# A decoder of six stages: mask load, bias matmuls, key clear and weight split moved to earlier places

## The diff under test

The narrow mask gets a semaphore of its own and is loaded right behind the narrow weights, before the second pair of x. The narrow bias matmul waits for the scaled weights alone; the addition of its result to the output bias moves from (0, 1) to (1, 0). The clear of the wide keys moves from (3, 0) to (0, 2). The weight split moves to (0, 3) for the queries and (1, 2) for the values, on ScalarE and GpSimd alike, with a semaphore for each load. The wide bias is no longer widened by VectorE: the matmul reads its column with a broadcast; the copy of the wide mask moves from (1, 2) to (2, 2). The spans for which some buffers are held change with it.

```diff
         self.xnT = sb("xnT", [C, 2, 2 * TOK], span=front)
         self.row_max = sb("row_max", [TOK, 4, 8])
 
-        self.scores = sb("scores", [TOK, 4, 8, TOK])
+        self.scores = sb("scores", [TOK, 4, 8, TOK], span=(4 * phase, last))
         self.probsT = sb("probsT", [TOK, 2, 8 * TOK])
         self.inv_sum = sb("inv_sum", [TOK, 2, HEADS])
         self.sumsT = sb("sumsT", [128, 2, 2 * TOK])
...
 
         self.w, self.cols, self.b_out = sb("w", [C, 4, C]), sb("cols", [C, 3]), sb("b_out", [TOK, C])
         self.k_bias = sb("k_bias", [C, QUADS])
-        setup = (min(4 * phase - 4, 9), max(0, 4 * phase))
+        setup = (min(4 * phase - 4, 9), max(1, 4 * phase))
         self.bv_wide, self.bo_wide = sb("bv_wide", [C, TOK], span=setup), sb("bo_wide", [TOK, C], span=setup)
         self.loaded, self.prepared, self.projected, self.b_out_ready = (
             core.sem(f"{name}_{what}") for what in ("loaded", "prepared", "projected", "b_out_ready"))
...
             self.line_psum, self.line_ready, self.line_stored, self.spread = (
                 core.sem(f"{name}_{what}") for what in ("line_psum", "line_ready", "line_stored", "spread"))
         else:
-            self.bias = sb("mask", [TOK, self.KL])
+            self.bias, self.mask_loaded = sb("mask", [TOK, self.KL]), core.sem(f"{name}_mask_loaded")
             if mask is not None:
                 self.mask_raw = sb("mask_raw", [TOK, self.KL], U8, setup)
         if not self.own:
...
         sync.dma_start(self.w[:, :, :], d["w"]).then_inc(self.weights_loaded, 16)
         sync.dma_start(self.cols[:, :], d["cols"]).then_inc(self.weights_loaded, 16)
 
+    def load_mask(self, sync):
+
+        sync.dma_start(self.bias[:, :], self.causal).then_inc(self.mask_loaded, 16)
+
     def setup_sync(self, sync):
         d = self.dram
-        sync.dma_start(self.bo_wide[:, :], d["b"].to_broadcast([TOK, C])).then_inc(self.loaded, 16)
         if self.relative is not None:
             sync.dma_start(self.table[:, :], self.relative["table"]).then_inc(self.loaded, 16)
             sync.dma_start(self.onehot[:, :], self.relative["onehot"]).then_inc(self.loaded, 16)
             self.loads = 5
+        elif self.mask is not None:
+            sync.dma_start(self.mask_raw[:, :], self.mask).then_inc(self.loaded, 16)
+            self.loads = 4
         else:
-            to, source = (self.bias, self.causal) if self.mask is None else (self.mask_raw, self.mask)
-            sync.dma_start(to[:, :], source).then_inc(self.loaded, 16)
-            self.loads = 2 if self.base == 0 else 4
+            self.loads = 1
+        sync.dma_start(self.bo_wide[:, :], d["b"].to_broadcast([TOK, C])).then_inc(self.loaded, 16)
 
     def spread_sync(self, sync):
 
...
         last.then_inc(self.scaled, 1)
 
     def setup_vector(self, dve):
-        dve.wait_ge(self.loaded, 16 * self.loads)
         if self.mask is not None:
+            dve.wait_ge(self.loaded, 16 * self.loads)
             dve.tensor_scalar(self.bias[:, :], self.mask_raw[:, :], 0, MASKED, ALU.not_equal, ALU.mult).then_inc(self.prepared, 1)
 
     def setup_tensor(self, pe):
 
         pe.wait_ge(self.scaled, 1)
-        pe.wait_ge(self.loaded, 16 * self.loads)
+        if self.relative is not None:
+            pe.wait_ge(self.loaded, 16 * self.loads)
         wait_all(pe, self.guards.get("setup", ()))
         pe.matmul(self.setup_psum[0], self.bv_wide[:, :], self.w[:, 3, :], start=True, stop=True).then_inc(
             self.projected, 1)
...
             elif self.mask is not None:
                 dve.wait_ge(self.prepared, 1)
             else:
-                dve.wait_ge(self.loaded, 16 * self.loads)
+                dve.wait_ge(self.mask_loaded, 16)
         if self.relative is not None:
             bias = self.bias[:, 8 * (chunk % 2):8 * (chunk % 2) + 8, :]
         else:
...
             return core.sbuf(f"{name}_{what}", shape, dt, (first, last))
 
         self.w_k = sb("w_k", [C, HEADS * DK], first=at - 5, last=at + 3)
-        self.w_hi = sb("w_hi", [C, 2, HEADS * DK], F32R, at - 2, at + 3)
-        self.w_lo = sb("w_lo", [C, 2, HEADS * DK], F32R, at - 2, at + 3)
+        self.w_hi = sb("w_hi", [C, 2, HEADS * DK], F32R, at - 4, at + 3)
+        self.w_lo = sb("w_lo", [C, 2, HEADS * DK], F32R, at - 4, at + 3)
         self.w_out = sb("w_out", [128, TILES, C], first=at - 5)
         self.cols, self.b_out = sb("cols", [128, 3, TILES], first=at - 5), sb("b_out", [TOK, C], first=at - 4)
         self.mask_bf = sb("mask_bf", [TOK, CTX], BF16, at - 4)
         self.raw = sb("w_raw", [C, 2, HEADS * DK], first=at - 5, last=at)
-        self.bv_wide = sb("bv_wide", [128, TILES, TOK], first=at - 4, last=at - 1)
         self.bo_wide = sb("bo_wide", [TOK, C], first=at - 5, last=at - 1)
         self.mask_raw = sb("mask_raw", [TOK, CTX], first=at - 5, last=at - 1)
-        self.k_wide = sb("k_wide", [128, 2, TILES, 2, 2, CTX], first=at - 1, last=at + 4)
+        self.k_wide = sb("k_wide", [128, 2, TILES, 2, 2, CTX], first=at - 5, last=at + 4)
         self.ctxT = sb("ctxT", [C, 2, 2, CTX], first=at - 1, last=at + 3)
         self.ctxT_hi = sb("ctxT_hi", [C, 2, 2, CTX], F32R, last=at + 3)
         self.ctxT_lo = sb("ctxT_lo", [C, 2, 2, CTX], F32R, last=at + 3)
...
         def sem(what):
             return core.sem(f"{name}_{what}")
 
-        self.raw_loaded, self.loaded, self.prepared, self.projected, self.rounded, self.lo_ready, self.b_out_ready = (
-            sem(what) for what in ("raw_loaded", "loaded", "prepared", "projected", "rounded", "lo_ready", "b_out_ready"))
+        self.raw_loaded = [sem("q_raw_loaded"), sem("v_raw_loaded")]
+        self.loaded, self.prepared, self.projected, self.rounded, self.lo_ready, self.b_out_ready = (
+            sem(what) for what in ("loaded", "prepared", "projected", "rounded", "lo_ready", "b_out_ready"))
         self.zeroed = sem("zeroed")
         self.ctx_loaded = [sem("ctx_loaded0"), sem("ctx_loaded1")]
         self.ctx_hi_ready, self.ctx_lo_ready, self.xnT_lo_ready = sem("ctx_hi_ready"), sem("ctx_lo_ready"), sem("xnT_lo_ready")
...
     def setup_sync(self, sync):
         d = self.dram
         for which, source in enumerate((d["wq"], d["wv"])):
-            sync.dma_start(self.raw[:, which, :], source).then_inc(self.raw_loaded, 16)
+            sync.dma_start(self.raw[:, which, :], source).then_inc(self.raw_loaded[which], 16)
         sync.dma_start(self.w_k[:, :], d["wk"]).then_inc(self.loaded, 16)
         sync.dma_start(self.w_out[:, :, :], d["wo"]).then_inc(self.loaded, 16)
         sync.dma_start(self.cols[:, :, :], d["cols"]).then_inc(self.loaded, 16)
...
         pool.memset(self.k_wide[:, :, :, :, :, :], 0.0).then_inc(self.zeroed, 1)
 
     def setup_scalar(self, act, which):
-        act.wait_ge(self.raw_loaded, 32)
+        act.wait_ge(self.raw_loaded[which], 16)
         act.copy(self.w_hi[:, which, :], self.raw[:, which, :]).then_inc(self.rounded, 1)
 
     def setup_vector(self, dve):
         dve.wait_ge(self.loaded, 16 * 5)
-        dve.tensor_copy(self.mask_bf[:, :], self.mask_raw[:, :])
-        dve.tensor_copy(self.bv_wide[:, :, :], self.cols[:, 2, :].unsqueeze(2).to_broadcast([128, self.TILES, TOK])
-                        ).then_inc(self.prepared, 1)
+        dve.tensor_copy(self.mask_bf[:, :], self.mask_raw[:, :]).then_inc(self.prepared, 1)
 
     def split_weights_gpsimd(self, pool, which):
         pool.wait_ge(self.rounded, which + 1)
...
 
     def setup_tensor(self, pe):
 
-        pe.wait_ge(self.prepared, 1)
+        pe.wait_ge(self.loaded, 16 * 5)
         wait_all(pe, self.guards["units"])
         for n in range(self.TILES):
-            last = pe.matmul(self.setup_psum, self.bv_wide[:, n, :], self.w_out[:, n, :],
+            last = pe.matmul(self.setup_psum, self.cols[:, 2, n:n + 1].to_broadcast([128, TOK]), self.w_out[:, n, :],
                              start=(n == 0), stop=(n == self.TILES - 1))
         last.then_inc(self.projected, 1)
 
...
             if r == 0:
                 wait_for(pe, self.kq_ready, p * 8 + 8)
                 if p == 0:
+                    pe.wait_ge(self.prepared, 1)
                     wait_all(pe, self.guards["scores"])
             for b in range(2):
 
...
                     core.load_pair(sync, d["x"], 0)
                     core.load_constants(sync, d["identity"], d["head_rows"])
                     self0.load_weights(sync)
+                    self0.load_mask(sync)
                     core.load_pair(sync, d["x"], 1)
                     self0.setup_sync(sync)
                     for pair in range(2, PAIRS):
...
                 for r in range(4):
                     if r == 0 and step + 1 < slots:
                         core.find_rstd(pool, step + 1)
-                    if (step, r) == (3, 0):
+                    if (step, r) == (0, 2):
                         cross0.setup_gpsimd(pool)
                     if (step, r) == (7, 0):
                         moe.setup_gpsimd(pool)
```

(13 more changed lines are left out.)

## The computation

```
layer 0: x += attn(norm(x))            16 heads of 8,  128 x 128 causal mask      "narrow", self0
         x += xattn(norm(x), ctx)      16 heads of 64, 77 keys, causal mask       "wide",   cross0
         x += experts(norm(x))         8 experts, two chosen                      moe
layer 1: x += attn(norm(x)), xattn(norm(x), ctx), columns(norm(x))
attn:    softmax(q k^T * scale + mask) v, then  @ W_out + b_out, with q, k, v = norm(x) @ W + b
```

## The kernel as it stood

| | |
|---|---|
| time, median of 3 runs | 435.76 us |
| profiled execution, own time | 440.46 us |
| its span on the slowest core (core 5) | 438.7 us |
| spans of the 8 cores | 429.5 to 438.7 us |
| TensorE busy | 86% of the span |
| VectorE busy | 72% |
| ScalarE busy | 51% |
| GpSimd busy | 45% |
| chain: TensorE, VectorE, issue, ScalarE, GpSimd | 60%, 20%, 9%, 5%, 3% |
| GpSimd busy, 48 to 57 us, core 5 | 9.00 of 9.00 us |
| TensorE busy, 48 to 57 us, core 5 | 5.42 of 9.00 us |

### Its profile

How to read it: one execution, slowest core, us unless ns; L and a number is a source line. 1 busy time by engine, 2 the same in 40 slices (tenths; PEclk the granted TensorE clock), 3 DMA queues, 4 the chain that set the end, 5 groups by cost and what they waited for, 6 DMA issues and landing times.

```text
span 438.7 us, 8832 instructions; the slowest of 8 cores (429.5 to 438.7 us)
## 1 busy us (share of the span) xinstructions
PE 376.9 (86%) x3329; PEld 305.7 (70%) x3329; DVE 317.4 (72%) x744; ACT 225.5 (51%) x377; POOL 198.2 (45%) x242
## 2 busy tenths in 40 slices
PE   2758886989999998979999997985998899978784
PEld 1335575668898986869999997863676677655464
DVE  2589837858786877875567675378999988872885
ACT  3359652463643565362222223225998888965431
POOL 3176895312311655230234422156667755743442
PEclk9969966999999999999898898897999999998999
DMA  5600000000370000040048730000000000000001
GB/s 106 200 0 2 2 1 0 1 8 1 114 184 1 0 2 2 1 64 2 17 90 97 87 86 0 1 1 0 9 9 2 9 10 1 1 2 0 1 12 39
DMA packets 13206, 12.83 MB, mean 29 GB/s; under 512 B 4219, under 2 KB 11563, under 8 KB 12780
## 3 DMA queue, kind: packets, MB, share of 16 engines
q1 hardware_dynamic: 13164, 12.26, 13.6%
HBM read 9.64 MB, written 2.62 MB: 28 GB/s over the span
## 4 chain that ended last, share of the span: by engine, by line
PE 60%; DVE 20%; issue 9%; ACT 5%; POOL 3%; DMA 2%; SPq 1%; POOLq 0%; DVEq 0%; ACTq 0%
PE banks L1365 7%; PE banks L425 7%; PE banks L414 4%; PE banks L1350 4%; PE banks L1351 4%; PE banks L1352 4%; PE banks L1043 3%; PE banks L441 3%; PE banks L1079 3%; PE banks L1054 3%; DVE narrow_b_row_max L560 2%; PE banks L1068 2%; DVE narrow_a_scores L554 2%; DVE narrow_b_scores L554 2%; PE banks L1021 2%
## 5 line engine op out<-in xcount | busy, mean ns | idle before, releaser
L348 POOL TENSOR_TENSOR narrow_b_scores<-narrow_b_scores,narrow_b_row_max 128x1024 f32<-128x1024 f32 (+1 forms) x32 | 49.7, 1563 | 18.2 <-DVE narrow_b_row_max L560 18.2
L1410 ACT ACTIVATE moe_gate<-banks 128x512 f32<-128x512 f32 x32 | 19.1, 597 | 67.2 <-PE banks L1352 67.2
L969 POOL TENSOR_TENSOR cross_probs<-cross_exps,cross_inv_sums 128x616 f32<-128x616 f32 x16 | 19.5, 1219 | 61.0 <-DVE cross_inv_sums L1236 61.0
L1476 DVE TENSOR_TENSOR moe_hidden<-moe_gate,banks 128x512 f32<-128x512 f32 x32 | 22.0, 687 | 28.6 <-ACT moe_gate L1410 28.4
L425 PE MATMUL banks<-ident,narrow_b_scores 128*128 128x128 f32 (+1 forms) x256 | 36.4, 288 | 5.3 <-ACT narrow_b_scores L478 4.2
L425 PEld LDWEIGHTS banks<-ident,narrow_b_scores 128*128 128x128 f32 (+1 forms) x256 | 29.4, 150 | 15.6 <-ACT narrow_b_scores L478 8.1
L484 ACT COPY narrow_b_probsT<-banks 128x1024 f32<-128x1024 f32 (+1 forms) x32 | 32.4, 1012 | 11.8 <-PE banks L425 11.5
L1365 PE MATMUL banks<-moe_wd,moe_hidden 128*128 128x128 f32 x256 | 37.8, 296 | 0.6 <-DVE moe_hidden L1476 0.5
L348 POOL TENSOR_TENSOR narrow_a_scores<-narrow_a_scores,narrow_a_row_max 128x1024 f32<-128x1024 f32 x16 | 30.7, 1928 | 15.7 <-DVE narrow_a_row_max L560 15.7
L1365 PEld LDWEIGHTS banks<-moe_wd,moe_hidden 128*128 128x128 f32 x256 | 34.8, 211 | 1.2 <-DVE moe_hidden L1476 0.7
L478 ACT ACTIVATE narrow_b_scores<-narrow_b_scores 128x1024 f32<-128x1024 f32 (+1 forms) x32 | 28.7, 898 | 6.9 <-POOL narrow_b_scores L348 6.8
(11 more groups left out here) (277 smaller groups left out, 1129.7 us busy)
## 6 DMA issues: line engine op xcount, KB each, us to landing
bias_lines<-self_line SPq DMA_DIRECT2D x1, 2048.0 KB, 23.8
moe_gate_raw<-in_moe_gate SPq DMA_DIRECT2D x1, 1024.0 KB, 5.9
moe_up_raw<-in_moe_up SPq DMA_DIRECT2D x1, 1024.0 KB, 10.5
moe_wd<-in_moe_down SPq DMA_DIRECT2D x1, 1024.0 KB, 13.7
self_bias<-bias_lines SPq DMA_DIRECT2D x1, 1024.0 KB, 5.6
x_all<-in_x SPq DMA_DIRECT2D x4, 128.0 KB, 5.9
self_w<-in_self_w SPq DMA_DIRECT2D x2, 256.0 KB, 2.8
cross_w_raw<-in_cross_wq SPq DMA_DIRECT2D x1, 512.0 KB, 7.7
```

The source lines that it names most:

```text
L348: pool.tensor_tensor(scores, scores, self.buf.row_max[:, chunk, :].unsqueeze(2).to_broadcast([TOK, 8, self.KL]), ALU.subtract).then_inc(se ...
L969: pool.tensor_tensor(self.probs[:, r % 2, :, :], self.exps[:, r % 2, :, :], self.inv_sums[:, r % 2, :].unsqueeze(2).to_broadcast([TOK, 8, ...
L1410: act.activation(self.gate[:, e % 2, :, :], self.bank_gate[e % 2].rearrange("p (f t) -> p f t", f=self.F_TILES), ACT.Silu).then_inc(self.g ...
L1476: dve.tensor_tensor(self.hidden[:, e % 2, :, :], self.gate[:, e % 2, :, :], self.bank_up[e % 2].rearrange("p (f t) -> p f t", f=self.F_TILES),
```

## Expected

Until about 70 us a chain passing between engines, none always full, was the bound. Start 0.8 + step 1 0.5 + step 3 4.7 = 6.0 us, from 435.76 to 429.8 us; range 427.0 to 432.6 us, 8 in 10.

## On the chip

The edit saved 1.3% of the run time.

The changed kernel takes 430.71 us (median of 4 runs, 429.37 to 432.42), the kernel before 435.63 us beside it; the ratio is 0.9869, with a 95% interval of 0.9837 to 0.9901. So it is faster by about 5 us. The execution profiled took 429.37 us, with spans of 423.2 to 427.5 us; the profile shows core 3.

What follows compares the result with a forecast made beforehand.

Steps and rivals of the forecast that it cites:

- Step 3: Main term: moving the clear of the wide keys off the chain in step 3 was to leave a gain of 4.7 us.
- the clear's term: In step 3, ahead of the first subtraction: GpSimd's clear of the wide keys leaves the chain, 4.15 us gained.
- the 0.9 and 0.7 us: In step 3 behind TensorE's long wait: eight transposes give back some 0.9 us, wide bias matmuls perhaps 0.7 us.
- What is given back in front of the wide stage: Where the wide stage waits on its own normalisation, 1 us of the step 3 gain was to be lost.
- adds little by itself: Taking the two weight splits of 2.38 us out of step 3 was to add little.
- The start and step 1: Start of the kernel, 0.8 us from an earlier value projection, and step 1, 0.5 us from dropping the bias widening.
- the dropped copy in step 1: In step 1 the chain goes through widening the wide bias, 0.60 us; dropping it was counted as 0.5 us gained.
- the 1.1 us: At the start, the value projection was to begin about 1.1 us sooner, the bias matmul fitting in before the keys.
- The rival: Second split delays step 2 by 2.38 us, row maxima hold step 3: 438.1 us; slower by over 0.5% had chance 0.04.

## Afterwards

### Why the prediction was right, and where it was not

**The main cause of the outcome, 435.6 to 430.7 us, is the clear of the wide keys, taken off the chain in step 3.** With the clear alone moved, the kernel took 432.3 us (ratio 0.989); with all of the change but the clear at its old place, it took 435.8 us (ratio 0.9994, 0.997 to 1.0017). In the changed kernel itself GpSimd no longer clears for 4.2 us ahead of the first subtraction, and TensorE waits 0.27 us there instead of 3.58 us. The prediction had said so, with 429.8 us as the likeliest time.

**Step 3.** The prediction counted 4.15 us for the clear, 0.9 us for the transposes behind it and 0.7 us for the bias matmuls, 5.75 us in all, as the work behind the long wait had run slowly. Between the first and the second addition to the residual (VectorE adds a pair's result to x; the two stand at the ends of step 3) the median core gained 5.0 us, 17.6 to 12.6 us. The mechanism is the one that was forecast: behind the standstill of 3.58 us TensorE was granted 0.50 of its clock, and in step 3 of the changed kernel, where it waits 0.27 us, 1.00. The size of the clear's term was off: from the first addition to the residual to the transposes behind the clear it was 10.11 us on every core and is 6.74 us now, 3.4 us and not 4.15 us, since with the clear gone the chain there goes through ScalarE, which writes the next queries and keys (0.48 and 1.83 us) before its exponent. From these transposes to the second addition the median core gained 1.6 us, the 0.9 and 0.7 us that were counted, but this sum fits by luck: it was read from core 5, the core that the profile shows, on which that part gained 2.9 us, and 0.4 us of the 1.6 us came from the splits, as the part is 6.25 us with the clear alone moved and 5.88 us with the splits moved as well.

**What is given back in front of the wide stage.** The prediction took off 1 us for it; 0.91 us were lost between the second addition to the residual and the first wide key products. The amount and the place were right; the cause, told next, was not in the prediction, so that the amount fits is partly luck.

**The step that failed** is the sentence that taking the two splits out of step 3 "adds little by itself". Inside step 3 it holds: with the clear gone, the stretch is 13.05 us with the splits in it and 12.6 us without them. Behind step 3 it does not. Taking them out moved GpSimd earlier, and with that onto another engine's short instruction: GpSimd's addition and subtraction for the last narrow pair came to lie over the first wide normalisation, which then took 2.46 us on every core instead of 0.59 us. TensorE stood still for 3.37 us there instead of 1.50 us, and behind that its granted clock fell to 0.50 on all eight cores. With the splits put back in steps 2 and 3 the kernel took 427.4 us (ratio 0.9815, 0.9763 to 0.9867). With the splits left where the change puts them and GpSimd's addition held until that normalisation was done, it took 427.35 us, beside 431.9 us for the changed kernel on the same chip. So this part of the change costs about 4 us, and the total, 4.9 us gained where 6.0 us had been forecast, came out near the forecast with this loss inside it. The kernel before had the same collision on some of its cores (0.60 to 2.71 us for the normalisation, 1.73 us in the median), which is why the loss against it is only 0.91 us at the key products.

**The start and step 1.** The prediction counted 0.8 us for the start and 0.5 us for the dropped copy in step 1, 1.3 us. By the first addition to the residual 0.58 us had come, 0.31 us of them by the first addition of the mask. The value projection does start when the keys are done. But the 1.1 us came from one core, on which the weights had landed early (5.82 us; the median of the cores is 6.12 us), so that it waited longer than most for the mask: in the median the value projection began some 0.8 us behind the keys, and after the change 0.05 us behind them. Also, the clear in step 0 stretched the second narrow normalisation from 0.6 to 4.25 us; with the clear held until that was done, the first scores came 0.2 to 0.5 us sooner and the time stayed the same within its interval, 430.45 us. In the time these terms do not show by themselves: the kernel with all of the change but the clear at its old place ran like the kernel before. That kernel has the collision at the wide normalisation on every core, however: it reached the second addition to the residual 0.8 us sooner than the kernel before (63.57 against 64.33 us) and had lost this by the first wide key products (70.16 against 70.02 us).

**The rival,** that step 3 is held by the row maxima and the second split delays step 2, is out: step 3 became 5.0 us shorter, 4.55 us of it with the clear alone moved, and the first addition to the residual behind step 2 came 0.58 us sooner, not later.

**What stays open.** Of the 4.5 us that the early arrival costs in the time, 2.5 us are there at the first wide key products and 3.6 us at the third addition to the residual, the slower clock behind the normalisation included; where the rest arises, further back in the kernel, was not followed. The kernel with the clear alone moved ran once in 426.65 us and three times in 432.0 to 432.8 us, and only the first was profiled, so what the other parts of the change add to it is not settled. They seem to add something: over all cores of these runs the spans have a median of 424.6 us, and 421.6 us in the runs with the whole change but the splits. No run here shows where that difference arises.

### What to carry to other kernels

Filling work that needs nobody's result (a clear, a split of weights) belongs where its engine is idle and nothing stands behind it; what it costs in a bad place is its own length plus what the waiting engine loses when it starts again. When an engine is made free sooner, look at what it will do next and beside which instruction of its neighbours: here a freed GpSimd ran into a VectorE instruction of 0.6 us that a whole stage waited for, and a single wait on GpSimd gave back 4 us. What a term is worth is not its own length when another engine is close behind: the clear took 4.2 us, and the chain became 3.4 us shorter there. Read a term of the sum from all cores, not from the one that the profile shows: here the wait for the mask and the slow work behind the clear were both longer on that core than on most.

### What the runs showed of the hardware

A GpSimd instruction can hold VectorE's scaled subtraction (tensor_scalar, 128x128 f32 from SBUF to SBUF) for its whole length: two of them take 0.60 us alone, 4.25 us beside a clear of 4.21 us that began 0.09 us earlier, and 2.46 us beside an addition and a subtraction of 0.73 and 1.90 us. The records of the last case, on core 3, split it into 0.61 and 1.93 us: the first came through when the addition ended, the second had to wait for the subtraction that followed. VectorE's additions of the mask from PSUM and its row maxima keep their length beside the same GpSimd work, 1.21 and 1.22 us, also beside the clear in step 3. The Trainium skill, page "SBUF — State Buffer", section "Who interferes with whom", says that VectorE's two-port modes, which tensor_scalar can enter, and GpSimd contend for one shared pair of ports, that the one that issues first has it for the whole instruction, and that the other is blocked entirely; the trace agrees, with 4.25 us against 0.60 us. When the two begin almost together, the order of the starts does not tell who gets through: on core 1 of the kernel before, the first of the two subtractions began 0.05 us ahead of GpSimd's addition and still took 0.86 us.

A clear is such a holder too, though it reads nothing: held until the normalisation was done, it left this at 0.60 us on all eight cores.

TensorE's granted clock fell from 1.00 to 0.50 late in or shortly behind a standstill of 3.58 us in step 3 of the kernel before and of 3.37 us in front of the wide stage of the changed kernel, on all eight cores each time. Behind a wait of 0.27 us in step 3 it stayed at 1.00 on all eight, and behind one of 1.50 us in front of the wide stage it fell on four of the eight.
